# Contexts, key and value weights in pieces of 2048 bytes a partition, key and query weights on ScalarE's queue

## The diff under test

The contexts are laid out so that each partition holds two neighbouring rows of a batch, one piece of 2048 bytes in memory in place of two of 1024; the order of the context positions within keys and values changes alike. Key and value weights are stored as two separate blocks, each with 2048 contiguous bytes a partition. The loads of the key weights and of the query weights are issued by ScalarE's queue, behind that of the vectors.

```diff
--- before.py
+++ after.py
@@ -54,7 +54,7 @@
         minus_half = sb("minus_half", [P, 2])
         mean_weight = sb("mean_weight", [P, 1])
         table_seed = sb("table_seed", [1, 2])
-        wkv = sb("wkv", [P, NG, 2 * H])
+        wkv = sb("wkv", [P, 2, NG, H])
         wq = sb("wq", [P, NG, H])
         vecs = sb("vecs", [P, 8, NG])
         packed = sb("packed", [P, 2 * NG * H + NG * S + H + S])
@@ -274,21 +274,19 @@
         @block.sync
         def _(sp):
             def load_c(b):
-                sp.dma_start(c_in[:, b], ctx_in[b].rearrange("(c p) h -> p c h", p=P)).then_inc(c_loaded[b], 16)
+                sp.dma_start(c_in[:, b].rearrange("p c h -> p (c h)"), ctx_in[b].rearrange("(p c) h -> p (c h)", c=NC)).then_inc(c_loaded[b], 16)
 
             def load_x(b):
                 sp.dma_start(x_in[:, b], x[b].rearrange("(c p) h -> p c h", p=P)).then_inc(x_loaded[b], 16)
 
             load_c(0)
             load_x(0)
-            sp.dma_start(wkv[:, :, 0:H], wkvT[:, :, 0:H]).then_inc(wk_in, 16)
             load_c(1)
-            sp.dma_start(wq[:], wqT).then_inc(wq_in, 16)
             load_x(1)
             for b in range(2, B):
                 load_c(b)
                 load_x(b)
-            sp.dma_start(wkv[:, :, H:2 * H], wkvT[:, :, H:2 * H]).then_inc(wv_in, 16)
+            sp.dma_start(wkv[:, 1], wkvT[:, 1]).then_inc(wv_in, 16)
             sp.dma_start(packed[:], pack).then_inc(pack_in, 16)
             sp.dma_start(prob_in[:], probs.rearrange("b (p c) s -> p b (c s)", p=P)).then_inc(progs_in, 16)
             for c in range(NC):
@@ -410,6 +408,8 @@
         @block.scalar
         def _(act):
             act.dma_start(vecs[:], vectors).then_inc(vecs_in, 16)
+            act.dma_start(wkv[:, 0], wkvT[:, 0]).then_inc(wk_in, 16)
+            act.dma_start(wq[:], wqT).then_inc(wq_in, 16)
             act.wait_ge(consts_dve, 2)
 
             act.activation(table_seed[:, 0:1], table_seed[:, 1:2], ACT.Exp)
@@ -845,7 +845,7 @@
                 dst = take_bank("keys", b)
                 for g in range(NG):
                     for k in range(NG):
-                        last = pe.matmul(dst[:, g], wkv[:, k, P * g:P * g + P], cnT[b][:, k],
+                        last = pe.matmul(dst[:, g], wkv[:, 0, k, P * g:P * g + P], cnT[b][:, k],
                                          start=(k == 0), stop=(k == NG - 1))
                 last.then_inc(k_psum, 1)
 
@@ -865,7 +865,7 @@
                 dst = take_bank("values", b)
                 for c in range(NC):
                     for k in range(NG):
-                        last = pe.matmul(dst[:, c], cnT[b][:, k, P * c:P * c + P], wkv[:, k, H:2 * H],
+                        last = pe.matmul(dst[:, c], cnT[b][:, k, P * c:P * c + P], wkv[:, 1, k],
                                          start=(k == 0), stop=(k == NG - 1))
                 last.then_inc(v_psum[b], 1)
 
@@ -1249,7 +1249,7 @@
         return v.reshape(2, 128).T
 
     shared = {
-        "wkvT": halves(w["W_qkv"][H:3 * H].T),
+        "wkvT": np.stack([halves(w["W_qkv"][H:2 * H].T), halves(w["W_qkv"][2 * H:3 * H].T)], axis=1),
         "wqT": halves(w["W_qkv"][0:H].T),
         "vectors": np.stack([column(v) for v in (w["g1"], w["beta1"], w["b_qkv"][0:H], w["b_qkv"][H:2 * H],
                                                  w["b_qkv"][2 * H:3 * H], w["g2"], w["beta2"], w["b_in"])], axis=1),
```

## The computation

```python
def _layernorm(x, g, b):
    mu = jnp.mean(x, axis=-1, keepdims=True)
    var = jnp.mean((x - mu) ** 2, axis=-1, keepdims=True)
    return (x - mu) * jax.lax.rsqrt(var + 1e-05) * g + b

# builder_state, base_state: (32, 256, 256); program_probs: (32, 256, 64); 8 heads of 32; states of 64
residual = builder_state
x = _layernorm(builder_state, g1, beta1)
base_n = _layernorm(base_state, g1, beta1)
x = residual + _mha(x, base_n, W_qkv, b_qkv, W_o, b_o)   # queries from x, keys and values from base_n
residual = x
xn = _layernorm(x, g2, beta2)
U = (xn @ W_in.T + b_in) @ Bmat
def step(s, u_t):
    s = jax.nn.silu(s @ A.T) + u_t
    return (s, s)
_, states = jax.lax.scan(step, zeros, U.transpose(1, 0, 2))
ssm_out = jnp.einsum('tbs,sh->bth', states, Cmat)
x = residual + ssm_out
mod = program_probs.mean(axis=1) @ W_prog.T + b_prog
return x + mod[:, None, :]
```

## Where the time went without the edit

| | |
|---|---|
| median of 3 runs | 194.54 us (194.14 to 194.65) |
| the profiled execution's own time | 195.77 us |
| span of its slowest core, which is profiled | 193.9 us (all cores: 191.8 to 193.9) |
| granted TensorE clock of that core, of the others | 0.988, 0.998 to 1.0 |
| spans of the other cores | 192.4, 192.4, 192.2, 191.8, 192.2, 193.4, 193.4 us |
| busy: TensorE, VectorE, ScalarE, GpSimd | 182.6, 84.0, 83.7, 32.2 us |
| first step of the recurrence | 62.19 us |
| DMA bytes and packets | 15.30 MB in 11246, of which 6732 under 2 KB |

### Its profile

The page is one execution under the profiler, slowest core; times in us unless marked ns, Lnnn a source line. Parts: engine busy times, 40 slices in busy tenths (PEclk is TensorE's granted clock), DMA queues, the critical chain, the costliest instruction groups (busy, mean ns, idle before and its releaser), DMA issues.

```text
span 193.9 us, 7928 instructions; the slowest of 8 cores (191.8 to 193.9 us)
## 1 busy us (share of the span) xinstructions
PE 182.6 (94%) x3556; PEld 113.2 (58%) x3556; DVE 84.0 (43%) x182; ACT 83.7 (43%) x351; POOL 32.2 (17%) x45
## 2 busy tenths in 40 slices
PE   6595988999999999999999999999999999999993
PEld 6464776777875566665665475575556646433340
DVE  0959699889664354667331132213133114110000
ACT  3253869678776333333333333333333333333331
POOL 1387995000001000211011002002001000200000
PEclk9999799999999999999999999999999999999998
DMA  4999801202599801212399930000001001001000
GB/s 131 252 276 270 171 19 47 54 0 58 131 206 203 173 19 42 50 38 59 76 190 219 204 86 4 3 22 13 3 3 30 5 3 30 0 3 30 0 8 22
DMA packets 11246, 15.30 MB, mean 79 GB/s; under 512 B 1452, under 2 KB 6732, under 8 KB 11212
## 3 DMA queue, kind: packets, MB, share of 16 engines
q1 hardware_dynamic: 11028, 14.77, 32.3%
q10 hardware_dynamic: 184, 0.02, 0.1%
HBM read 5.35 MB, written 1.05 MB: 33 GB/s over the span
## 4 chain that ended last, share of the span: by engine, by line
PE 81%; DMA 6%; DVE 4%; SPq 4%; issue 2%; ACT 1%; ACTq 0%
PE unit L982 34%; PE unit L1216 13%; PE bank L922 7%; DMA rows_sb<-in_x 5%; PE bank L995 4%; PE unit L1019 4%; PE unit L882 3%; PE bank L868 3%; PE bank L858 3%; PE unit L1033 2%; PE bank L848 2%; PE bank L975 2%; DMA probs_exp<-rows_sb 2%; SPq L277 2%; DVE neg_max L562 1%
## 5 line engine op out<-in xcount | busy, mean ns | idle before, releaser
L982 PE MATMUL unit<-packed 128*32 128x96 f32 (+3 forms) x498 | 108.3, 312 | 0.0
L520 ACT ACTIVATE yu<-unit 64x4 f32<-64x4 f32 x247 | 42.2, 171 | 82.8 <-PE unit L1216 82.8
L1216 PEld LDWEIGHTS unit<-yu,packed 128*32 128x32 f32 x992 | 35.8, 108 | 55.4 <-ACT yu L520 46.8
L1216 PE MATMUL unit<-yu,packed 128*32 128x4 f32 x992 | 57.6, 183 | 0.2 <-DVE yu L686 0.2
L982 PEld LDWEIGHTS unit<-packed 128*32 128x32 f32 x498 | 41.6, 110 | 0.0
L922 PE MATMUL bank<-v_aug,probs_exp 128*32 128x33 f32 x896 | 31.7, 202 | 0.0
L479 ACT ACTIVATE rows_sb<-unit,neg_max 128x256 f32<-128x256 f32 x64 | 24.5, 486 | 4.9 <-DVE neg_max L562 4.8
L395 POOL TENSOR_TENSOR rstd<-rstd,minus_half 128x1 f32<-128x1 f32 x8 | 4.4, 552 | 114.8 <-DVE rstd L672 87.6
L562 DVE TENSOR_REDUCE neg_max<-unit 128x4 f32<-128x1024 f32 x16 | 19.0, 1216 | 4.4 <-PE unit L882 4.3
L922 PEld LDWEIGHTS bank<-v_aug,probs_exp 128*32 128x32 f32 x896 | 19.9, 110 | 0.6 <-DMA probs_exp<-rows_sb 0.4
L572 DVE STREAM_TRANSPOSE rows_sb<-rows_sb 128x1024 f32<-128x1024 f32 x16 | 19.8, 1236 | 0.3
(11 more groups left out here) (100 smaller groups left out, 180.6 us busy)
## 6 DMA issues: line engine op xcount, KB each, us to landing
probs_exp<-rows_sb SPq DMA_DIRECT2D x24, 256.0 KB, 5.4
probs_exp<-rows_sb SPq DMA_DIRECT2D x32, 64.0 KB, 2.0
rows_sb<-in_ctx SPq DMA_DIRECT2D x4, 256.0 KB, 6.4
rows_sb<-in_x SPq DMA_DIRECT2D x4, 256.0 KB, 7.4
resid<-in_x SPq DMA_DIRECT2D x4, 256.0 KB, 8.9
out<-out_sb SPq DMA_DIRECT2D x7, 128.0 KB
packed<-in_pack SPq DMA_DIRECT2D x1, 736.0 KB, 10.7
wkv<-in_wkvT SPq DMA_DIRECT2D x2, 256.0 KB, 7.7
```

Source lines behind the costliest of these rows:

```text
L520: act.activation(state(t)[0:S], z_bank, ACT.Silu).then_inc(y_ready, 1)
L982: pe.matmul(clock_bank[:, 0:columns], aT2[:, 0:HD], woT[:, 0, 0:columns], start=True, stop=True, tile_position=(0, P - HD))
L1216: z = pe.matmul(z_bank[HD * i:HD * i + HD], aT2[:, HD * i:HD * i + HD], state(t - 1), start=True, stop=True, tile_position=(0, HD * i))
```

## Expected

The prediction took a serial recurrence starting at 62.19 us to set the end, behind a prologue hanging on loads. From 194.54 us it took 0.9 us at the first maximum and 0.1 us of clock: about 193.5 us, range 192.3 to 194.8.

## On the chip

Run time went up by 1.4%.

The kernel became slower: 197.53 us median (196.79 to 197.86) against 194.59 us (194.14 to 194.91), a ratio of 1.014 with a 95% interval of 1.0094 to 1.0186.

What follows compares the result with a forecast made beforehand.

Steps and rivals of the forecast that it cites:

- The recurrence sets the end and only its start can move: End of the kernel: a serial recurrence of 255 steps begins at 62.19 us; the change is worth only what moves that beginning.
- The issues come 0.5 to 1.2 us sooner: Prologue: two issues, 0.70 and 0.47 us, leave SyncE's row, so every load behind them is issued 0.5 to 1.2 us sooner.
- The last x lands 1.0 to 1.5 us sooner: Prologue loads: earlier issues and fewer pieces make the last x, landing at 15.65 us before, land 1.0 to 1.5 us sooner.
- VectorE reaches its statistics sooner and 0.9 us is gained: Prologue: VectorE finishes its statistics sooner and reaches the first maximum earlier than 18.17 us, counted as 0.9 us.
- The 1.3 us that were said to be had at most: At the first maximum: 18.17 less 16.80 us, where its scores end, caps the gain unless first context and x land sooner.
- The clock gives back 0.1 us: Second query projection, 3.08 us against the first's 1.97: a shorter TensorE gap may save part, counted as 0.1 us.
- The strongest way to the other side: Start: key weights on a second queue delay the first x about 1 us; with colder clock 195.5 us; slower given 0.14.

## Afterwards

### Why the prediction was wrong

The prediction was 193.5 us, 1.0 us less than before; measured were 197.53 us, 2.9 us more than before and outside the range of 192.3 to 194.8 us. The main cause is the load of the first x: with the key weights issued beside it from ScalarE's queue it landed at 7.4 us in the mean of the cores and at 9.0 us on the core where it came last, in place of 5.1 and 5.9 us. By 4.2 us SyncE's queue, with the first context and this x, had moved 0.35 MB in place of 0.51 MB in the mean, and ScalarE's 0.20 MB. With the long pieces kept and the weights back in SyncE's queue behind that x, it landed at 4.7 us and the kernel took 194.97 us, a ratio of 0.998 (0.9952 to 1.0007). With all loads in one queue but the key weights ahead of x, it landed at 7.3 us and the ratio was 1.0098 (1.0067 to 1.0129).

- **The recurrence sets the end and only its start can move: right.** From the start of the recurrence to the end of the span the slowest cores took 131.7 us before and after; the start went from 62.2 to 64.3 us on them, and from 60.7 to 62.4 us in the mean.
- **The issues come 0.5 to 1.2 us sooner: right, and a little too small.** The second context was issued at 1.70 in place of 2.50 us, the second x and the third context 1.4 us sooner. **The last x lands 1.0 to 1.5 us sooner: too much.** It landed at 14.6 in place of 15.3 us in the mean, 0.7 us sooner. With the pieces alone it stayed at 15.3 us, with the queue alone at 15.4 us; neither half of the change made the last x earlier by itself.
- **VectorE reaches its statistics sooner and 0.9 us is gained: this is the step that failed.** Its sum took for granted that the first x and with it the scores of the first batch stay where they are, since "no late load held up" the query projection. On the slowest core of the kernel before the first x had landed at 5.1 us, 0.6 us before VectorE turned to it at 5.8 us, and the whole chain from statistics to scores hung on it. With the key weights beside it, its statistics started at 9.0 us on the slowest core and the scores at 21.2 in place of 15.7 us. What was gained on the late loads was then worth nothing: VectorE was through with all statistics and waited 2.78 us for the scores, and between 0.9 and 2.8 us on every core. Even before, the scores were the last to come on two of the eight cores. (The 1.3 us that were said to be had at most are 1.4 us by the same two numbers; nothing hangs on it.)
- **The clock gives back 0.1 us: the other way.** TensorE stood idle for 3.56 us on the slowest core, the granted clock was 0.56 between 10 and 15 us, and the key projection took 3.75 in place of 1.97 us. A longer warm-up kept the clock at 1.0 on six of eight cores and cut the way from the first x's statistics to the recurrence from 55.0 to 54.1 us in the mean; by that, about 0.9 us goes with the lower clock (one profiled execution of each). In the time of that run the gain did not show (ratio 1.0175, 1.0114 to 1.0236), and its first x came later still, at 7.8 us in the mean; whether that is all the reason is not shown.
- **The strongest way to the other side** was named: the first x later by 1 us, with a colder clock, 195.5 us. The mechanism was the right one, its size too small: x came 2.3 us later in the mean, and the latest of the eight 3.1 us later. What fits this size is a lull in the DMA rate: on core 1 of the kernel before the rate fell from about 390 GB/s to under 50 GB/s at 4.4 us, after 0.51 MB, just enough for the first context and the first x. A load that takes a share of these first 0.5 MB pushes x behind the lull, by more than the 0.8 us that its 256 KB take at 330 GB/s. That the lull makes the size is argued and not shown, as no run was without it. It is not the whole: loads issued behind x take a part too. On the slowest core of the changed kernel SyncE's queue had moved 1.06 MB when x landed, twice the 0.52 MB of the first context and x; on the same core before it had moved 0.55 MB.

Landings and time over the kernels tried (landings in us, means of eight cores in one profiled execution; ratio to the kernel before from the timed runs, so that the last two columns need not go in step):

| kernel | first x | key weights | recurrence starts | ratio |
|---|---|---|---|---|
| before | 5.1 | 8.0 | 60.7 | 1 |
| long pieces, weights in SyncE's queue behind x | 4.7 | 7.0 | 60.4 | 0.998 |
| short pieces, weights in ScalarE's queue | 6.1 | 8.1 | 60.9 | 1.0036 |
| long pieces, one queue, key weights ahead of x | 7.3 | 4.9 | 62.2 | 1.0098 |
| the changed kernel | 7.4 | 6.7 | 62.4 | 1.014 |
| short pieces, one queue, key weights ahead of x | 8.6 | 7.0 | 63.5 | 1.0152 |
| changed, with a longer warm-up of TensorE | 7.8 | 7.6 | 61.9 | 1.0175 |
| changed, first x ahead of the weights in ScalarE's queue, context 1 beside it | 7.2 | 10.3 | 61.8 | 1.0126 |
| changed, weights wait for the first x | 4.9 | 14.1 | 65.4 | 1.0233 |

The last row shows that it was the weights: with them held back x lands early although context 1 follows it at once in the same queue, but the weights then come far too late. What was not settled is why the DMA rate has its lull, which every kernel here shows, how much of the 2.3 us is the lull's, whether a second queue does harm beyond the loads that it puts ahead of x or at its side, and what the time would be with the clock kept up and x as late as in the changed kernel. In the run with the first x ahead of the weights in ScalarE's queue, two cores had this x at 5.7 and 6.0 us and the last x at 13.0 and 14.0 us; their recurrence started at 58.9 and 59.4 us, earlier than on any core of the kernel before (60.0 us). So the gain that was forecast exists where the first x is hardly late.

### What to carry to other kernels

At the start of this kernel the order in which loads reach the DMA engines counted more than the number of queues: key weights ahead of the first x cost 1.0 to 1.5% in one queue, the second queue alone, with short pieces, 0.4%. So a load whose consumer opens every later stage goes as far to the front as it can, with nothing at its side in another queue that is wanted later. When issues are moved to a second queue, write down for each load what runs beside it now, and check the loads that land just in time, not only the one that the chain of waits names; those have no row of idle time. Here a load that went early from the second queue took the place of x, and one that went at 4.6 us moved no byte for about 4 us while the other queue was deep.

### What the runs showed of the hardware

- The DMA rate has a lull some 3.5 to 6 us into the span, of unequal depth: on all eight cores of all nine kernels it was under 150 GB/s in at least one slice of 0.2 us between 3.4 and 6.4 us. So on core 1 of before it fell from 389 to 15 GB/s in about 1.2 us and was over 300 GB/s again 1.2 us later, on core 3 it fell from 302 to 128 GB/s. Two loads of 256 KB, one behind the other in the queue, that land on either side of it lie 2 to 3 us apart in the mean of the cores (5.1 and 8.0 us in the kernel before, 4.9 and 7.3 us with all loads in one queue and the key weights ahead of x).
- A second queue is no second path. The Trainium skill ("DMA: Bandwidth & Descriptors", "Issuing engines are not separate DMA queues") says that loads of either queue run on the same 16 DMA engines and interleave, so that another issuer saves only issue time; the runs agree: the second context was issued 0.8 us and the second x 1.4 us sooner, the last x landed 0.7 us sooner, and the first x 2.3 us later. By 4.2 us the two queues together had moved 0.55 MB, the one queue before 0.52 MB.
- The share of the two queues went with the length of the pieces: beside x in pieces of 1024 bytes, key weights in pieces of 1024 bytes landed behind it on all cores (8.1 against 6.1 us in the mean), in pieces of 2048 bytes ahead of it (6.7 against 7.4 us). By 4.2 us ScalarE's queue had moved 0.04 MB with the short and 0.20 MB with the long pieces. The contexts in SyncE's queue had the same length as the weights each time, so which of the two lengths matters is not shown.
- Loads of one queue overlap, and one lands later than its bytes would have it: with the key weights ahead of x in one queue, x landed on the slowest core when the queue had moved 1.34 MB, though the loads up to it are 0.79 MB.
- A load issued while the other queue is deep can wait long: key weights issued at 4.6 us into ScalarE's queue, with six loads of SyncE's outstanding and more issued after, took 10.1 us to land on the slowest core. From 4.8 to 8.8 us their queue moved nothing and SyncE's 0.79 MB; from 8.8 to 14.8 us it was 0.48 against 1.21 MB. A load of the same size issued into SyncE's queue at the same moment took 11.9 us. In the kernel before none of the loads of 256 KB up to the last x took over 9.5 us.
